# Other SBUF places for the tiles and the weights of a three-layer cross network kernel

## The chip, the cores and the metric

The kernel runs on one core of one Trainium2 chip. The metric is the device time of one execution in microseconds; lower is better.

## The reference

Input `x0` has shape (512, 32, 64): 512 samples, 32 fields, 64 embedding places. Three cross layers follow, each a product of the layer before with `x0`, weighted over both field axes, and the three are summed over the embedding and put through one output column.

```python
def _cin_layer(W, b, xk, x0):
    return jnp.einsum('ohm,bhd,bmd->bod', W, xk, x0) + b[None, :, None]
h1 = _cin_layer(W1, b1, x0, x0)
h2 = _cin_layer(W2, b2, h1, x0)
h3 = _cin_layer(W3, b3, h2, x0)
stacked = jnp.concatenate([h1, h2, h3], axis=1)
pooled = stacked.sum(axis=2)
return pooled @ W_out + b_out
```

Everything is float32.

## The kernel before

**Staging.** The samples are worked through in 8 granules of 64 samples; a granule is 4 chunks (`g` = 0 to 3) of 16 samples, so there are 32 chunks. A chunk is 128 partitions by 1024 columns, held in two halves of 512 columns (`HALVES`, `BANK`). Granule 0 and the last three are written out, granules 1 to 4 run in a loop of two granules a turn (`over_granules`, L160).

**Precision.** Matmuls of the main loop take operands of type fp32r, 4 bytes an element. A float32 value is split into a rounded part and a rest, so a product is three matmuls: rounded tile with rounded weight (L633), rounded tile with weight rest (L634), tile rest with rounded weight (L637). The lines L627 and L628 do the same with `low_hi` and `low_lo` on the four kinds of input stacked in `stack`.

**One chunk on TensorE.** 32 matmuls of 128x512: `roll` C (2, L558), `lows` (4), tiles CC and AC (6 each), `roll` D (2), tiles DD and AD (6 each). The tiles are `t` = CC, DD, AC, AD = 0, 1, 2, 3, and `t` picks a slice of 512 bytes a partition in `w_hi` and `w_lo`. Before each matmul the array is loaded with its 128x128 weights (LDWEIGHTS), written by the compiler, also where two matmuls in a row use the same ones.

**The other engines.** ScalarE squares and rounds (`squared`, `ac_high`, `x_high`, `square_high`, `square_full`) and empties the output (`uv_out`). VectorE makes the products with `x_rep` (L458), the rests of the squares (L463) and the sums over the embedding (L468). GpSimd rounds `z` for tile AD (L270), makes the rests of tiles AC and AD (L274), and in granules 0 to 5 also the rests of the input two granules ahead (`x_low` L257, `sq_low` L262). SyncE's queue moves the input (L189), repeats it over partitions into `x_rep` (L194) and stacks `parts` into `stack` (L202). Tiles `z`, `z_hi`, `z_lo`, `uv` have two slots, used by turns.

**The start.** Weights are loaded, 192 small matmul records (L569, L578) combine W3, W2 and `W_out`, ScalarE copies the result out (L368 to L375), VectorE makes the symmetric weights (`sym`, L482 to L496), and L588 turns them.

**Where the tensors lie.** `sb(name, shape)` (L71) takes SBUF bytes one tensor behind another, in the order of the lines, each at the next multiple of 32 bytes of each partition. The first free such place is byte 16512, which is 8 x 2048 + 128, and `x_all` begins there. From `x_all` to `uv` every tensor's row is a multiple of 4096 bytes, so all of them, and every half of 512 columns (2048 bytes) in them, begin 128 bytes past a multiple of 2048. The sizes of the smaller tensors that follow, summed up, put the matmul weights here:

| operand | bytes past a multiple of 2048, before | after |
|---|---|---|
| `x_all`, `x_rep`, `parts`, `stack`, `z`, `z_hi`, `z_lo`, `uv` and each half in them | 128 | 0 |
| `w_hi`, `w_lo`, slices CC, DD, AC, AD | 1152, 1664, 128, 640 | 0, 512, 1024, 1536 |
| `rolls`, slices C, D | 1664, 128 | 0, 512 |
| `low_hi`, `low_lo` | 1152, 1664 | 1024, 1536 |

Of the kernel before, what the change touches and what calls it, by code (L numbers as in the profile page):

```python
# [8 lines left out]
F32R = mybir.dt.float32r  # L9
# [4 lines left out]
P = 128  # L14
# [9 lines left out]
TILES = 4  # L24
# [34 lines left out]
def build(nc, x, W1, b1, W2, b2, W3, b3, W_out, b_out, turns_in, rolls_in, picks_in, y):  # L59
# [10 lines left out]
    with ExitStack() as ctx:  # L70
        def sb(name, shape, dt=F32):  # L71
            return ctx.enter_context(nc.sbuf_tensor(name, shape, dt))
# [4 lines left out]
        acc = ctx.enter_context(nc.psum_tensor("acc", [P, 4, BANK], F32))  # L77
        sums = ctx.enter_context(nc.psum_tensor("sums", [P, 2, HALVES, BANK], F32))

        x_all = sb("x_all", [P, GRANULES * COLS])  # L80
        x_rep = sb("x_rep", [P, QUADS, COLS])
        parts = sb("parts", [P, 2, KINDS, COLS])
# [2 lines left out]
        z_hi = sb("z_hi", [P, 2, TILES, COLS], F32R)  # L85
        z_lo = sb("z_lo", [P, 2, TILES, COLS], F32R)
        uv = sb("uv", [P, 2, COLS])
        uv_sum = sb("uv_sum", [P, QUADS, GRANULES * BJ])
        x_sum = sb("x_sum", [P, GRANULES * BJ])

        turns = sb("turns", [P, 4, P])
        rolls_f = sb("rolls_f", [P, 2 * P])
        rolls = sb("rolls", [P, 2, P], F32R)
        picks = sb("picks", [P, QUADS + 1, QUADS])

        cols = sb("cols", [P, 8])
# [4 lines left out]
        sym = sb("sym", [P, TILES * QUADS, FIELDS])  # L101
        eight = sb("eight", [P, FIELDS])
        w_sq = sb("w_sq", [P, 2, P])
        w_hi = sb("w_hi", [P, TILES, P], F32R)
        w_lo = sb("w_lo", [P, TILES, P], F32R)
        low_hi = sb("low_hi", [P, P], F32R)
        low_lo = sb("low_lo", [P, P], F32R)
        beta = sb("beta", [P, 2])
        beta_pick = sb("beta_pick", [P, QUADS])
        b23 = sb("b23", [P, P])  # L110
# [610 lines left out]
```

## Time and profile before

| | |
|---|---|
| median of 3 runs | 267.68 us (267.44 to 269.37) |
| the profiled execution's own time | 269.42 us |
| its span, first to last instruction | 267.6 us |
| TensorE busy | 254.8 us, 95% of the span |
| GpSimd busy | 224.5 us, 84% |
| ScalarE busy | 216.0 us, 81% |
| VectorE busy | 202.1 us, 76% |
| DMA moved | 39.67 MB, mean 148 GB/s |

PE is TensorE's matmuls, PEld its weight loads, DVE VectorE, ACT ScalarE, POOL GpSimd, SP SyncE; a trailing q is an engine's instruction queue (its DMA issues). Times are us from the start of the span. The timeline's rows are start, duration, engine, line, operation, output <- inputs, shapes, count; rows with x2 hold two instructions in a row. Matmuls are pipelined and their ends are modelled, so one "lasts" 0.39 us while the next starts 0.23 us after it: the distance between two starts is what counts. The windows view gives the busy time of each engine in a stretch with the number of instructions in brackets, then the granted clock, the share of DMA and GB/s. Idle time of an engine that isn't the bottleneck costs nothing.

### The profile page before, as it was taken

To read this page: it belongs to the slowest core of one execution; us is meant where nothing else is said; L and a number is where in the kernel's file an instruction comes from. 1 tells how busy PE (TensorE), PEld (TensorE's weight loads), DVE (VectorE), ACT (ScalarE), POOL (GpSimd) and SP (SyncE) were. 2 spreads that over 40 slices of the span, in tenths; PEclk is the share of its full clock that TensorE was granted. 3 is DMA by queue.
4 is the path that set the end of the run, shared out by engine and by line. 5 is a ranking of instruction groups with operands and counts; after the bars stand their busy time and mean duration, and the time that the engine had idled before them with its cause. 6 is when DMAs were issued, how large, how long until landed. Compare 5 with 4: busy or idle time off the path is not lost.

```text
span 267.6 us, 3964 instructions
## 1 busy us (share of the span) xinstructions
PE 254.8 (95%) x1246; PEld 212.1 (79%) x1246; DVE 202.1 (76%) x211; ACT 216.0 (81%) x238; POOL 224.5 (84%) x125
## 2 busy tenths in 40 slices
PE   2879999999999999999999999999999999999993
PEld 2778777888888888888888888888888888888882
DVE  0035679878887888978887888788897888888862
ACT  2177578998889988998889888998899888877842
POOL 6324579899989999899989998999989998877760
PEclk9999999999999999999999999999999999999998
DMA  6999799888767767685769676685765576500000
GB/s 138 222 203 206 178 213 221 200 193 200 176 157 158 170 157 168 151 192 127 168 150 210 138 176 157 157 198 129 171 149 113 128 173 149 130 0 0 0 2 0
DMA packets 29951, 39.67 MB, mean 148 GB/s; under 512 B 21216, under 2 KB 21360, under 8 KB 29872
## 3 DMA queue, kind: packets, MB, share of 16 engines
q1 hardware_dynamic: 29184, 38.82, 65.1%
q10 hardware_dynamic: 528, 0.66, 1.1%
q8 instruction: 8, 0.13, 0.2%
q0 software_dynamic: 224, 0.01, 0.1%
q14 instruction: 7, 0.06, 0.1%
HBM read 5.91 MB, written 0.00 MB: 22 GB/s over the span
## 4 chain that ended last, share of the span: by engine, by line
PE 88%; DMA 4%; SPq 2%; ACT 2%; DVE 1%; issue 0%; DVEq 0%
PE acc L633 22%; PE acc L634 22%; PE acc L637 22%; PE sums L558 11%; PE acc L628 5%; PE acc L627 5%; DMA x_all<-x 4%; SPq L209 2%; PE acc L588 1%; ACT x_all L368 1%; SPq L207 1%; DVE uv_sum L544 1%; DVE sym L482 0%; ACT parts L321 0%; ACT parts L324 0%; ACT parts L327 0%
## 5 line engine op out<-in xcount | busy, mean ns | idle before, releaser
L274 POOL TENSOR_TENSOR z_lo<-z,z_hi 128x1024 fp32r<-128x1024 f32 x64 | 154.0, 2409 | 22.3 <-ACT z_hi L343 19.7
L463 DVE TENSOR_TENSOR z_lo<-sums,z_hi 128x1024 fp32r<-128x1024 f32 x64 | 78.1, 1220 | 35.1 <-ACT sums L337 34.7
L633 PE MATMUL acc<-z_hi,w_hi 128*128 128x512 f32 x256 | 100.8, 394 | 0.0
L634 PE MATMUL acc<-z_hi,w_lo 128*128 128x512 f32 x256 | 100.4, 392 | 0.0
L336 ACT ACTIVATE z_hi<-sums 128x1024 fp32r<-128x1024 f32 x62 | 63.7, 1027 | 26.0 <-DVE z L458 26.0
L458 DVE TENSOR_TENSOR z<-sums,x_rep 128x1024 f32<-128x1024 f32 x64 | 77.8, 1216 | 2.5 <-PE sums L558 1.9
L637 PE MATMUL acc<-z_lo,w_hi 128*128 128x512 f32 x256 | 79.1, 390 | 0.0
L337 ACT ACTIVATE sums<-sums 128x1024 f32<-128x1024 f32 x62 | 63.4, 1023 | 0.0
L633 PEld LDWEIGHTS acc<-z_hi,w_hi 128*128 128x128 f32 x256 | 48.6, 190 | 10.3 <-DVE w_lo L503 0.2
L634 PEld LDWEIGHTS acc<-z_hi,w_lo 128*128 128x128 f32 x256 | 48.6, 190 | 10.2
L637 PEld LDWEIGHTS acc<-z_lo,w_hi 128*128 128x128 f32 x256 | 48.0, 188 | 10.0
L558 PE MATMUL sums<-stack,rolls 128*128 128x512 f32 x128 | 40.5, 400 | 0.1
L468 DVE TENSOR_REDUCE uv_sum<-uv 128x1024 f32 (+1 forms) x31 | 37.5, 1209 | 0.0
L349 ACT ACTIVATE uv<-acc,beta 128x1024 f32<-128x1024 f32 x31 | 34.4, 1108 | 0.0
L343 ACT ACTIVATE z_hi<-z 128x1024 fp32r<-128x1024 f32 x32 | 33.6, 1049 | 0.0
L270 POOL CAST z_hi<-z 128x1024 fp32r<-128x1024 f32 x32 | 33.4, 1044 | 0.0
L558 PEld LDWEIGHTS sums<-stack,rolls 128*128 128x128 f32 x128 | 24.0, 192 | 6.1 <-issue 1.0
L628 PE MATMUL acc<-stack,low_lo 128*128 128x512 f32 x64 | 24.9, 389 | 0.0
L627 PE MATMUL acc<-stack,low_hi 128*128 128x512 f32 x64 | 24.9, 389 | 0.0
L257 POOL TENSOR_TENSOR parts<-x_all,parts 128x1024 fp32r<-128x1024 f32 x7 | 16.8, 2402 | 8.2 <-ACT parts L321 8.2
L262 POOL TENSOR_TENSOR parts<-parts 128x1024 fp32r<-128x1024 f32 x7 | 16.9, 2408 | 0.0
L321 ACT ACTIVATE parts<-x_all 128x1024 fp32r<-128x1024 f32 (+1 forms) x8 | 8.4, 1050 | 8.6 <-DMA x_all<-x 8.6
(78 smaller groups left out, 122.9 us busy)
## 6 DMA issues: line engine op xcount, KB each, us to landing
x_rep<-x_all SPq DMA_DIRECT2D x128, 128.0 KB, 2.3
stack<-parts SPq DMA_DIRECT2D x128, 128.0 KB, 2.3
x_all<-x SPq DMA_DIRECT2D x8, 512.0 KB, 4.5
x_all<-W SPq DMA_DIRECT2D x2, 256.0 KB, 4.5
x_all<-W SPq DMA_DIRECT2D x1, 512.0 KB, 11.5
z<-W ACTq DMA_DIRECT2D x1, 256.0 KB, 5.9
turns<-turns_in ACTq DMA_DIRECT2D x1, 256.0 KB, 8.5
rolls_f<-rolls_in ACTq DMA_DIRECT2D x1, 128.0 KB, 7.7
```

The lines of the kernel that those rows point to most:

```text
L274: nc.gpsimd.tensor_tensor(z_lo[:, s, t, :], z[:, s, t - AC, :], z_hi[:, s, t, :].bitcast(F32), ALU.subtract).then_inc(LO[t], 1)
L336: nc.scalar.activation(z_hi[:, s, t, :], bank, ACT.Square).then_inc(rounded, 1)
L337: nc.scalar.activation(bank, bank, ACT.Square).then_inc(whole, 1)
L458: nc.vector.tensor_tensor(z[:, s, t - AC, :], flat(sums[:, t - AC, :, :]), x_rep[:, ng, :], ALU.mult).then_inc(ac_done if t == AC else ad_ ...
L463: nc.vector.tensor_tensor(z_lo[:, s, t, :], flat(sums[:, t, :, :]), z_hi[:, s, t, :].bitcast(F32), ALU.subtract).then_inc(LO[t], 1)
L468: nc.vector.tensor_reduce(uv_sum[:, g, bass.ds(G * BJ, BJ)], uv[:, s, :].rearrange("p (j d) -> p j d", d=EMB), AX_X, ALU.add).then_inc(sum ...
L558: mm = nc.tensor.matmul(sums[:, t, h, :], rolls[:, t, :], stack[:, g, h * BANK:(h + 1) * BANK], start=True, stop=True)
L627: nc.tensor.matmul(out(h), low_hi[:], cut, start=start, stop=False)
L628: mm = nc.tensor.matmul(out(h), low_lo[:], cut, start=False, stop=False)
L633: nc.tensor.matmul(out(h), w_hi[:, t, :], cut, start=start, stop=False)
L634: nc.tensor.matmul(out(h), w_lo[:, t, :], cut, start=False, stop=False)
L637: return nc.tensor.matmul(out(h), w_hi[:, t, :], z_lo[:, s, t, h * BANK:(h + 1) * BANK], start=False, stop=t == AD)
```

## The change

A tensor of 1920 bytes a partition that nobody uses is put first, so that `x_all` and all behind it move up by 1920 bytes, and the five weight tensors are taken from their lines further down and put right behind `uv`. No instruction is added, removed, reordered or resized; only addresses differ. The small tensors behind move as well.

```diff
+        sb("unused", [P, 480])
         x_all = sb("x_all", [P, GRANULES * COLS])
...
         uv = sb("uv", [P, 2, COLS])
+        w_hi = sb("w_hi", [P, TILES, P], F32R)
+        w_lo = sb("w_lo", [P, TILES, P], F32R)
+        rolls = sb("rolls", [P, 2, P], F32R)
+        low_hi = sb("low_hi", [P, P], F32R)
+        low_lo = sb("low_lo", [P, P], F32R)
         uv_sum = sb("uv_sum", [P, QUADS, GRANULES * BJ])
...
-        rolls = sb("rolls", [P, 2, P], F32R)
...
-        w_hi = sb("w_hi", [P, TILES, P], F32R)
-        w_lo = sb("w_lo", [P, TILES, P], F32R)
-        low_hi = sb("low_hi", [P, P], F32R)
-        low_lo = sb("low_lo", [P, P], F32R)
```

## Rows read from the trace of the kernel before

**Rows 1.** The page: busy time and instructions by engine, then the closing chain's shares.

```profile
PE 254.8 (95%) x1246; PEld 212.1 (79%) x1246; DVE 202.1 (76%) x211; ACT 216.0 (81%) x238; POOL 224.5 (84%) x125
...
PE 88%; DMA 4%; SPq 2%; ACT 2%; DVE 1%; issue 0%; DVEq 0%
```

**Rows 2.** The timeline of PE in one steady chunk and the next's start.

```profile
102.87 0.62 PE L558 MATMUL sums<-stack,rolls 128*128 128x512 f32 x2
103.32 0.39 PE L627 MATMUL acc<-stack,low_hi 128*128 128x512 f32 x1
103.55 0.39 PE L628 MATMUL acc<-stack,low_lo 128*128 128x512 f32 x1
...
104.23 0.39 PE L633 MATMUL acc<-z_hi,w_hi 128*128 128x512 f32 x1
104.45 0.39 PE L634 MATMUL acc<-z_hi,w_lo 128*128 128x512 f32 x1
...
105.59 0.39 PE L633 MATMUL acc<-z_hi,w_hi 128*128 128x512 f32 x1
105.81 0.39 PE L634 MATMUL acc<-z_hi,w_lo 128*128 128x512 f32 x1
...
107.40 0.39 PE L633 MATMUL acc<-z_hi,w_hi 128*128 128x512 f32 x1
107.63 0.39 PE L634 MATMUL acc<-z_hi,w_lo 128*128 128x512 f32 x1
...
108.76 0.39 PE L633 MATMUL acc<-z_hi,w_hi 128*128 128x512 f32 x1
108.99 0.39 PE L634 MATMUL acc<-z_hi,w_lo 128*128 128x512 f32 x1
...
110.12 0.61 PE L558 MATMUL sums<-stack,rolls 128*128 128x512 f32 x2
```

**Rows 3.** The timeline of PE near the start of the first chunk.

```profile
27.15 0.63 PE L634 MATMUL acc<-z_hi,w_lo 128*128 128x512 f32 x1
...
29.71 0.46 PE L634 MATMUL acc<-z_hi,w_lo 128*128 128x512 f32 x1
30.01 0.39 PE L633 MATMUL acc<-z_hi,w_hi 128*128 128x512 f32 x1
```

**Rows 4.** The timeline of PE at the end of the last chunk.

```profile
261.43 0.39 PE L637 MATMUL acc<-z_lo,w_hi 128*128 128x512 f32 x1
261.65 0.28 PE L697 MATMUL sums<-w,b 128*128 128x4 f32 x2
```

**Rows 5.** Weight loads grouped by line and shape: count, busy us, mean ns.

```profile
L633 PEld LDWEIGHTS acc<-z_hi,w_hi 128*128 128x128 f32 x256 | 48.6, 190 | 10.3 <-DVE w_lo L503 0.2
L558 PEld LDWEIGHTS sums<-stack,rolls 128*128 128x128 f32 x128 | 24.0, 192 | 6.1 <-issue 1.0
L627 PEld LDWEIGHTS acc<-stack,low_hi 128*128 128x128 f32 x64 | 12.0, 188 | 2.5
```

**Rows 6.** Windows: a steady granule's stretch, and a late one.

```profile
102.00:131.00 29.00, 29.00 (x129) 23.91 (x128) 24.34 (x25) 26.05 (x28) 27.78 (x15) 1.00 0.73 163
218.00:247.00 29.00, 29.00 (x130) 24.01 (x129) 24.97 (x26) 23.50 (x25) 23.84 (x13) 1.00 0.34 76
```

**Rows 7.** POOL: a timeline row with its wait, and L274's range of durations.

```profile
108.06 2.41 POOL L274 TENSOR_TENSOR z_lo<-z,z_hi 128x1024 fp32r<-128x1024 f32 x1 [0.90 <-ACT z_hi L343]
...
L274 POOL TENSOR_TENSOR z_lo<-z,z_hi x58: 2396/2408/2427, 43.0 to 249.2; 128x1024 fp32r<-128x1024 f32 x58
```

**Rows 8.** The timelines of the start: small matmuls on PE, loads awaited by ACT.

```profile
15.04 7.30 PE L578 MATMUL acc<-v_w,x_all 64*64 64x49 f32 x64 [2.98 <-DVE v_w L476]
...
12.40 1.06 ACT L321 ACTIVATE parts<-x_all 128x1024 fp32r<-128x1024 f32 x1 [7.09 <-DMA x_all<-x]
...
17.36 1.06 ACT L321 ACTIVATE parts<-x_all 128x1024 fp32r<-128x1024 f32 x1 [1.51 <-DMA x_all<-x]
```

## The prediction

> **What bounds the kernel now.** I read the page's busy times and its closing chain first: the chain is PE for 88%, and PE is busy for 95% of the span [rows 1]. Next I read PE's timeline in the steady part, start by start. From one chunk's first `roll` to the next chunk's is 110.12 - 102.87 = 7.25 us for 32 matmuls, 0.2266 us each, and each start stands 0.22 to 0.23 us behind the last, whichever line it is [rows 2]. The windows of 29 us, about one granule of four chunks, show PE busy for all 29.00 us at granted clock 1.00, with GpSimd at 27.78 and ScalarE at 26.05 us behind it [rows 6]. So from about 30 us to the last chunk's end at 261.65 us TensorE paces the kernel, and what a change is worth is its effect on the 0.2266 us between two starts.
>
> How many of these are there? The program has 32 x 32 = 1024 matmuls of 128x512. Four `roll`s and eight of L633 and L634 stand before 30.01 us, which leaves 1012. 1012 x 0.2266 = 229.3 us, and 30.01 to 261.65 is 231.6 us [rows 3, 4]; the other 2.3 us are the small matmuls of `turn_late` and a few early gaps. One nanosecond more or less per matmul is therefore 1.01 us.
>
> The first chunk shows the same matmul at the lower clock. From 27.15 to 29.71 us there are six intervals, 2.56 us, 0.4267 us each, which is 512 columns at 1.2 GHz with nothing on top; from 30.01 us on the spacing is that of the upper level, 2.4 GHz (the windows view gives 1.00 for this early stretch too, so I go by the spacing) [rows 3]. Half of 0.4267 is 0.2133 us. The steady matmul takes 0.0133 us more than 512 columns need. Those 13.3 ns, 32 columns' worth, are all that a better place can take from a matmul: 1012 x 0.0133 = 13.5 us.
>
> **The change, part by part.** It adds and removes no instruction, DMA, wait or queue entry, so there is no term for issue. What is left is whether an access takes another time at another place.
>
> *The weights against the tiles.* TensorE reads weights while it streams a tile. Before, with the tiles at 128 bytes past a multiple of 2048, the weights stand 1024 (CC), 1536 (DD), 0 (AC) and 512 (AD) bytes from the tiles' place within 2 KB, `rolls` 1536 and 0, `low_hi` and `low_lo` 1024 and 1536. After, the same four distances are dealt out anew: 0, 512, 1024, 1536 for the tiles, 0 and 512 for `rolls`, 1024 and 1536 for the lows. The trace of before already has all four, and none stands out: CC from 104.23, AC from 105.59, DD from 107.40 and AD from 108.76 us each have 0.22 or 0.23 us to their second start, and the lows at 103.32 and 103.55 likewise [rows 2]. The loads take 188 to 192 ns whichever tensor they read [rows 5]. So this part is worth 0, from both sides, and it holds for loss as for gain: at distance 0, where the two reads would collide if they could, there were 8 of 32 matmuls before (tile AC and `roll` D) and there are 8 of 32 after (tile CC and `roll` C).
>
> *The tiles against each other.* `x_all` to `uv` all move by the same 1920 bytes, so their distances are kept. A collision between TensorE's reads and the writes of ScalarE, VectorE, GpSimd or DMA to those tiles would be the same after, and there is hardly one to see: with all of them busy the matmuls keep their step [rows 2, 6]. Worth 0.
>
> *The tiles' own start, 128 to 0 bytes past a multiple of 2 KB.* Here the trace has no second place to compare with: every streamed half in the loop begins at 128. The bounds are the 13.3 ns above for a gain, and, for a loss, the same 13.3 ns as the only size that a place-dependent run-in could have in these rows. What speaks for the full gain is one coincidence: 128 bytes are 32 elements, and 32 columns at 2.4 GHz are 13.3 ns. If TensorE fetched from the boundary below and threw the first 128 bytes away, that would be the surplus exactly. What speaks for nothing is that the surplus is absent at the lower clock [rows 3]: thrown-away columns that went through the array would cost 26.7 ns there. They would have to be lost in a fetch that alone bounds the upper level, and then a fixed start-up of each fetch explains the rows equally well, and needs no boundary. A unit that wastes 128 bytes at the head must also be at least 256 bytes wide and yet waste nothing at the tail, where the half ends 128 bytes past a boundary too. I take 0, nearer to the fixed start-up, and keep both ends.
>
> The Trainium skill (SBUF — State Buffer, Door 1: The DMA port swizzle) says that SBUF is read in lines of 16 bytes and that a penalty comes with crossing to a new line. Both 128 and 0 are multiples of 16, so by that rule the number of lines is the same and the change is worth nothing. No row here shows a line's size.
>
> *The other engines.* GpSimd, ScalarE, VectorE and DMA read and write the moved tiles too. None sets PE's pace. GpSimd is the nearest: in a steady granule it waits once, 0.90 us [rows 7]. Its ten long operations a granule would each have to grow by 0.09 us (from 2.41) before PE waited for it; L274 itself varies by only 2396 to 2427 ns over 58 executions [rows 7]. Hidden, worth 0.
>
> *The start.* Until 22.3 us the core loads and combines weights. ScalarE waits for the first input to 12.40 and for the second to 17.36 us, and the second wait, 1.51 us, is in the shadow of the 64 records of L578 that run from 15.04 to 22.34 us [rows 8]. A DMA that wrote an aligned row faster could move only the wait for the first input and what leads to L578. The wait before L578 is 2.98 us, so at most 3 us and, as the inputs come from HBM, I take 0.
>
> The sum is 0 on the profiled span of 267.6 us, whose own time is 269.42. That execution is 1.74 us above the median of 267.68, at the top of the runs shown; with a change of 0 I predict the median, **267.7 us**, with 266.3 to 269.4 as the likeliest case's own range.
>
> **The rivals.**
>
> *A. The surplus is the misplaced start (faster).* All matmuls step by 0.2133 us. The full 13.5 us don't come out, because GpSimd is next. In granules 0 to 5 it has ten long operations and can follow only until its wait of 0.90 us is used up: 6 x 0.90 = 5.4 us [rows 7]. In the last two granules `x_low` and `sq_low` are gone and it is busy for 23.84 of 29 us [rows 6]; there the 256 matmuls gain in full, 256 x 0.0133 = 3.4 us. Together 8.8 us: 258.9 us. With some of GpSimd's slack lost to waits on ScalarE (26.05 of 29 us busy) I put this case at 260 us, 258.5 to 263; were only half the surplus gone (6.7 us), GpSimd would still bind in the first six granules, and the sum is 5.4 + 1.7: 260.6. Below 0.90 us a granule, that is 7 ns a matmul, the gain comes through whole, 1.01 us per ns. Chance 0.23. The Trainium skill (TensorE: Matmul & The Clock Gate, Back-to-back issue gap) gives 215.7 ns for 512 columns of bf16 at the upper clock. Its value at the lower clock, exactly 512 columns, agrees with 0.4267 us here; its upper one is 11 ns under this kernel's 226.6. If that is what a well-placed operand reaches, the sum is 5.4 + 256 x 0.011 = 8.2 us, 259.5 us, by that page; it is a figure for 2-byte elements, so the trace neither bears it out nor denies it.
>
> *B. A start on the boundary is worse (slower).* Mechanism: the first fetch of a streamed half and the first of its weights now begin on multiples of 512 bytes or 2 KB together, and one waits for the other. At its price of one more surplus, 1012 x 0.0133 = 13.5 us, the time is 281.2 us; it decides, over 1%, from 2.7 / 1.012 = 2.6 ns a matmul. Against it stands the distance 0 that tile AC and `roll` D have already with no cost [rows 2]; for it only that the absolute place 0 was never tried. Chance 0.07.
>
> *C. The start is shortened by faster DMA writes.* Up to 3 us as above, 264.7 us at the end; but L578 must have its weights as well, and those come from HBM. Chance 0.03, most of it within 1%.
>
> **How the numbers follow.** Nothing changes: 0.67. A: 0.23, B: 0.07, C: 0.03. A measurement of this kernel can tell about 1% from no change, 2.7 us. Faster by over 1% is A and a third of C, 0.24; slower 0.07; within 1% 0.69. The range takes in the likeliest case and reaches into A far enough that what is left out is the better half of A and B, about 0.19: 261.0 to 270.0.
>
> **What would show it.** Steady starts of PE 0.2266 us apart and a chunk of 7.25 us after: the step on the surplus was right. Starts at 0.213 to 0.216 us in the last two granules, with GpSimd's wait of 0.90 us gone in the earlier ones: A. Starts above 0.229 us, alike in all lines: B; above it in tile CC and `roll` C alone: the distance to the weights counts after all. First `roll` before 22.0 us: C. Loads of 188 to 192 ns and L274 at 2.41 us should stay. What would make me wrong is a fetch wider than 128 bytes, which no row of before can exclude.

## The result, and the profile after

| | before | after |
|---|---|---|
| median of 20 runs | 268.08 us | 266.55 us |
| ratio of the runs | | 0.9938, 95% interval 0.9921 to 0.9954 |
| span of the profiled execution | 267.6 us | 265.3 us |

The change saves 1.5 us, 0.6%. One of the 20 runs before took 888.05 us; the ratio leaves it out. The saving is inside the predicted range and within 1%, but the forecast was of no change at all, and the interval excludes that.

The steady part first. PE's timeline of the kernel after, in the same chunk as [rows 2]; lines are two further down in the file:

```profile
102.40 0.61 PE L560 MATMUL sums<-stack,rolls 128*128 128x512 f32 x2
102.85 0.39 PE L629 MATMUL acc<-stack,low_hi 128*128 128x512 f32 x1
103.08 0.39 PE L630 MATMUL acc<-stack,low_lo 128*128 128x512 f32 x1
...
105.12 0.39 PE L635 MATMUL acc<-z_hi,w_hi 128*128 128x512 f32 x1
105.35 0.39 PE L636 MATMUL acc<-z_hi,w_lo 128*128 128x512 f32 x1
...
109.65 0.62 PE L560 MATMUL sums<-stack,rolls 128*128 128x512 f32 x2
```

A chunk takes 109.65 - 102.40 = 7.25 us, as before; the loop has gained nothing. The windows view and the form row of GpSimd's L276 (L274 before) answer to [rows 6, 7]:

```profile
102.00:131.00 29.00, 29.00 (x130) 23.92 (x129) 24.33 (x25) 26.10 (x27) 27.78 (x15) 1.00 0.71 163
...
L276 POOL TENSOR_TENSOR z_lo<-z,z_hi x57: 2389/2411/2436, 46.0 to 248.7; 128x1024 fp32r<-128x1024 f32 x57
```

GpSimd's 27.78 of 29 us and 2.41 us an operation are those of before. So the saving is ahead of the loop, and the DMA queues show a difference. Page part 3 of the kernel before, then of the kernel after (queue, packets, MB, share of 16 engines' span; q10 carries ScalarE's DMA issues, W1, `rolls_f` and `turns` among them):

```profile
q1 hardware_dynamic: 29184, 38.82, 65.1%
q10 hardware_dynamic: 528, 0.66, 1.1%
```

```profile
q1 hardware_dynamic: 29184, 38.82, 64.0%
q10 hardware_dynamic: 528, 0.66, 0.9%
```

The same packets, less time. These are shares of two single executions; what makes them shorter is shown further down, by e5 and e6. Here is where the start differs. ScalarE's timeline after; the two rows of L323 answer to [rows 8]:

```profile
12.58 1.06 ACT L323 ACTIVATE parts<-x_all 128x1024 fp32r<-128x1024 f32 x1 [7.26 <-DMA x_all<-x]
...
15.98 1.06 ACT L323 ACTIVATE parts<-x_all 128x1024 fp32r<-128x1024 f32 x1
...
22.55 0.49 ACT L370 ACTIVATE x_all<-acc 64x384 f32<-64x384 f32 x1 [1.22 <-PE acc L580]
```

Before, ScalarE waited for the second granule's input until 17.36 us. In the profile after, it doesn't wait for it at all, and further down it waits 1.22 us for TensorE instead.

**One trap in comparing these two profiles.** Their spans differ by 2.3 us, but 1.8 us of it is the last DMA, of `y`. VectorE's L548 starts at 263.74 us before and ends the span 3.9 us later; after, L550 starts at 263.24 and the end comes 2.1 us later. The other profiles have 2.1 us at old places (e0, e2, e6, e9, e13, e16) and at new ones, except e10 and e11 with 3.8 and 3.6 us at old and new places. So the long last DMA goes with no place, and the two profiles show only 0.5 us of the change.

### The profile page after: what moved, and what is told of

Its sections match the earlier page's. It is cut to its first block, busy times and chain, and to the rows that moved or that the text cites. A ratio compares the mean times of both kernels' runs of the same rounds, so it can differ in the third digit from the quotient of the medians.

```text
span 265.3 us, 3964 instructions
## 1 busy us (share of the span) xinstructions
PE 254.1 (96%) x1246; PEld 211.1 (80%) x1246; DVE 202.1 (76%) x211; ACT 216.2 (81%) x238; POOL 224.6 (85%) x125
## 4 chain that ended last, share of the span: by engine, by line
PE 91%; DMA 4%; DVE 2%; ACT 2%; SPq 1%; issue 0%; DVEq 0%
PE acc L639 22%; PE acc L635 22%; PE acc L636 21%; PE sums L560 11%; PE acc L629 5%; PE acc L630 5%; DMA x_all<-x 4%; PE acc L580 3%; PE acc L590 1%; SPq L209 1%; DVE uv_sum L546 1%; DVE parts L475 0%; DVE sym L484 0%; ACT parts L323 0%; ACT z_hi L345 0%
## 5 line engine op out<-in xcount | busy, mean ns | idle before, releaser
L276 POOL TENSOR_TENSOR z_lo<-z,z_hi 128x1024 fp32r<-128x1024 f32 x64 | 154.0, 2411 | 23.1 <-ACT z_hi L345 20.5
L635 PE MATMUL acc<-z_hi,w_hi 128*128 128x512 f32 x256 | 100.1, 391 | 0.3 <-DVE w_lo L505 0.2
L635 PEld LDWEIGHTS acc<-z_hi,w_hi 128*128 128x128 f32 x256 | 48.2, 188 | 11.1 <-DVE w_lo L505 0.6
L323 ACT ACTIVATE parts<-x_all 128x1024 fp32r<-128x1024 f32 (+1 forms) x8 | 8.4, 1048 | 7.3 <-DMA x_all<-x 7.3
```

Of the source, the lines that this page charges most:

```text
L276: nc.gpsimd.tensor_tensor(z_lo[:, s, t, :], z[:, s, t - AC, :], z_hi[:, s, t, :].bitcast(F32), ALU.subtract).then_inc(LO[t], 1)
L635: nc.tensor.matmul(out(h), w_hi[:, t, :], cut, start=start, stop=False)
```

## The experiments

"Old places" means `x_all` 128 bytes past a multiple of 2 KB, as before. Ratios are to the kernel before, each with its 95% interval. Comments in the diffs are this document's, and some lines are shortened (`...`).

**e0_same_places.** One empty line more in the file, nothing else.

> The kernel before, with one empty line more, so that its places and instructions are the same. It measures what two programs alike differ by, and gives a second profile of the old places. Every theory: ratio 1.000 within 0.2%. Theory S (the gain is made in the start and the end of the kernel, by DMAs at better places): x_all begins 128 bytes past a multiple of 256 here, so the page's share of the ACT queue's DMAs (q10) stays at 1.1% as in the profile before, against 0.9% after. Theory L (luck: the two single profiles differ by when TensorE's clock rose, 30.0 against 27.1 us, and by the last DMA, 3.2 against 1.4 us): this profile may well have a rise near 27 us or a last DMA of 1.4 us, with nothing changed.

Measured: 1.0004 (0.9979 to 1.0028). The span is 265.9 us, 1.7 us under the first profile of the same program, with the last DMA at 2.1 us. Alike programs agree; single spans don't.

**e1_filler_alone and e2_weights_alone.** The two halves of the change.

```diff
+        sb("unused", [P, 480])                      # e1 only
         x_all = sb("x_all", [P, GRANULES * COLS])
...
         uv = sb("uv", [P, 2, COLS])
+        w_hi, w_lo, rolls, low_hi, low_lo           # e2 only, moved up from below
```

> The unused tensor of 1920 bytes alone; the weights stay on their old lines, now 1024 and more bytes past a multiple of 2 KB but at multiples of 128 (w_hi at 1024 past 2048). Theory S: the whole gain is here, ratio 0.994 (266.4 us), because all DMA targets and sources from x_all to turns are at multiples of 512 bytes. Theory W (it is the weights' place, or both together): 1.000. Steady PE starts 0.2267 us apart in either.

Measured: 0.9921 (0.9890 to 0.9951), 265.96 us.

> The five weight tensors right behind uv, no unused tensor: everything from x_all to uv keeps its place 128 bytes past a multiple of 2 KB. Theory S: nothing, ratio 1.000 within 0.2%, as no DMA touches the weights. Theory W: 0.994 or part of it.

Measured: 1.0007 (0.9987 to 1.0028). The whole gain is the filler's; the weights' places are worth nothing.

**e3_at_256 and e9_at_192.** Other fillers, 128 and 64 bytes.

```diff
+        sb("unused", [P, 32])     # e3; [P, 16] in e9
         x_all = sb("x_all", [P, GRANULES * COLS])
```

> An unused tensor of 128 bytes in place of 1920: the tiles begin 256 bytes past a multiple of 2 KB, a multiple of 256 but not of 512. Theory S in the form that DMA packets pay for a start off a multiple of 256 bytes: the same gain as the filler of 1920, ratio 0.994. If 512 bytes or 2 KB are what counts: 1.000. Steady PE starts 0.2267 us apart.

Measured: 0.9949 (0.9926 to 0.9972).

> An unused tensor of 64 bytes: the tiles begin 192 bytes past a multiple of 2 KB, on 64 but not on 256. Theory S in the form that a start off a multiple of 256 bytes costs: as the kernel before, ratio 1.000 within 0.25%, and packets of the first loads as slow as before (ACT queue's share 1.0 to 1.1%). If the tiles' odd place at 128 alone was bad, or any move helps: 0.994.

Measured: 1.0011 (0.9987 to 1.0034). A start at 256 bytes past 2 KB gains, one at 192 doesn't. With the start at 0 (e1) that is two multiples of 256 that gain and two other starts, 128 and 192, that don't; more were not tried. So a multiple of 256 bytes is enough. The Trainium skill (DMA: Bandwidth & Descriptors, How a descriptor splits into AXI transactions) says that a transaction must start at a multiple of 256 bytes and that a descriptor starting elsewhere costs extra beats. It says so of reads; the runs here agree on the boundary, and what pays for it here are packets that are written to SBUF.

**e5_x_all_moved and e6_rest_moved.** Which tensors count.

```diff
+        sb("unused", [P, 480])                      # e5
         x_all = sb("x_all", [P, GRANULES * COLS])
+        sb("unused_too", [P, 32])                   # e5; in e6 ("unused", [P, 480]) stands here alone
         x_rep = sb("x_rep", [P, QUADS, COLS])
```

> The unused tensor of 1920 bytes before x_all and one of 128 bytes behind it: x_all, which takes the input, W2 and W3, begins at a multiple of 2 KB, everything from x_rep on keeps a start 128 bytes past one (turns, rolls_f and W1 in z among them). Theory S by packets: the 128 packets of 256 bytes a DMA engine that bring the first input cost some 5 ns less each, 0.7 us, and those of turns and rolls_f some 0.5 us together; so about half the gain, ratio 0.997 to 0.9975. If only the input's packets count, 0.994. Theory R (what counts is anything behind x_all, such as the copies to x_rep and stack): 1.000.

Measured: 0.9945 (0.9922 to 0.9969).

> The unused tensor of 1920 bytes behind x_all: the opposite. x_all stays 128 bytes past a multiple of 2 KB, all from x_rep on begins at a multiple of it or of 512 bytes. Theory S by packets: the smaller half, ratio 0.9975 to 0.998. If only the input counts: 1.000. Theory R: 0.994.

Measured: 1.0018 (0.9994 to 1.0042). It is `x_all` alone, the target of the input's loads (and of W2 and W3). I had expected some of the gain from `turns` and `rolls_f`: a miss, and so is Theory R. The other readers of `x_all`, which moved with it, keep their times: ScalarE's first operation takes 1.06 us and the W2 matmuls 7.3 us in every profile. What differs is the DMAs' rate. The DMA view of 8 to 10 us, e6, then e5:

```profile
DMA packets 1194, 0.59 MB, mean 296 GB/s; under 512 B 1031, under 2 KB 1057, under 8 KB 1185
q10 hardware_dynamic: 173, 0.29, 53.2%
```

```profile
DMA packets 1205, 0.70 MB, mean 351 GB/s; under 512 B 1048, under 2 KB 1052, under 8 KB 1180
q10 hardware_dynamic: 150, 0.27, 35.4%
```

In this window the six profiles of old places in the table below have 259 to 296 GB/s and the five of new ones 349 to 365, without overlap. q10's own targets (W1, `rolls_f`, `turns`) lie at new places in e6 and at old ones in e5, and yet its packets are the shorter ones in e5. So they go with the place of `x_all`, whose loads run at the same time, and not with their own.

**e7_extra_loads_old and e8_extra_loads_new.** More of the suspected packets.

```diff
+            for k in range(QUADS):
+                sp.dma_start(x_rep[:, k, :] ..., x_dram[k + 2]).then_inc(extra_in, 16)
             load_x(0, x0_in)
...
+            sp.wait_ge(extra_in, 16 * QUADS)
             sp.wait_ge(x0_in, 16)
```

> The old places with four more loads of a granule of the input, 512 KB each in packets of 256 bytes, into the four slots of x_rep ahead of the first load of x_all; the copies to x_rep wait for them. They are not used; they delay the start. Each DMA engine gets 512 packets more. Theory S (packets off a multiple of 256 bytes take some 25 ns against 19): 512 x 25 = 12.8 us more, about 280.5 us. The other theories give no difference between this kernel and the next beyond the 1.6 us that the filler gives without the loads.

Measured: 277.01 us, 1.0363 (1.0334 to 1.0392).

> The same four loads with the unused tensor of 1920 bytes in front. Theory S: 512 x 19 = 9.7 us more than the filler alone, about 276 us, so that this kernel is 4 to 5 us faster than the one before it. If the packets' place is worth nothing and the gain lies elsewhere: 1.6 us faster.

Measured: 274.19 us, 1.0235 (1.0208 to 1.0263), 2.8 us under e7. The direction is right, the size smaller than the 4 to 5 us expected. The DMA view of 12 to 17 us has, but for one packet, only these of 256 bytes; e7, then e8:

```profile
DMA packets 4345, 1.12 MB, mean 224 GB/s; under 512 B 4344, under 2 KB 4344, under 8 KB 4344
...
q1 hardware_dynamic: 4344, 1.10, 118.3%
```

```profile
DMA packets 5049, 1.29 MB, mean 258 GB/s; under 512 B 5048, under 2 KB 5048, under 8 KB 5048
...
q1 hardware_dynamic: 5049, 1.29, 114.8%
```

A share above 100% means that packets overlap on an engine. So there are two prices. One packet lasts 16 engines x 5 us x 1.183 / 4344 = 21.8 ns at old places and 16 x 5 x 1.148 / 5049 = 18.2 ns at new ones, 3.6 ns less. But an engine gets through one every 16 x 5 us / 4344 = 18.4 ns and every 15.8 ns, 2.6 ns less, and it is this that moves a landing. Both come from one window of one execution each, and shorter windows scatter: 230 against 232 GB/s from 12 to 14 us, 220 against 276 from 14 to 17 us. The timelines also say why the difference between the kernels is not larger. ScalarE and PE of e7, then of e8:

```profile
21.78 1.06 ACT L325 ACTIVATE parts<-x_all 128x1024 fp32r<-128x1024 f32 x1 [16.47 <-DMA x_all<-x]
...
24.42 7.29 PE L582 MATMUL acc<-v_w,x_all 64*64 64x49 f32 x64 [12.53 <-DVE v_w L480]
```

```profile
18.10 1.06 ACT L326 ACTIVATE parts<-x_all 128x1024 fp32r<-128x1024 f32 x1 [12.79 <-DMA x_all<-x]
...
22.20 7.33 PE L583 MATMUL acc<-v_w,x_all 64*64 64x49 f32 x64 [10.28 <-DMA x_all<-W]
```

The first input comes 3.7 us earlier, but the W2 matmuls only 2.2 us: in e8 they wait for W2 itself. 640 packets an engine stand before the end of the first input here, so 3.7 us are 5.8 ns a packet, over twice the 2.6 ns of the window; the direction is shown, the price only within this factor.

**e10_long_rows_old and e11_long_rows_new.** The second granule's input in fewer, longer packets. The rows then hold the elements in another order, so these two kernels leave out the right order of the second granule and serve for timing alone.

```diff
-            load_x(1, x_in)
+            sp.dma_start(x_cols(1), x....rearrange("(G p c) -> G p c", p=P, c=COLS)[1]).then_inc(x_in, 16)
```

> Old places; the second granule's input is loaded in rows of 4096 bytes, 1024 packets instead of 2048 x 256 bytes, so that its elements are in another order. Read from eight profiles: the symmetric weights begin at the later of two times, 0.94 us after the last record of the W2 matmuls starts, or 5.69 us after ScalarE gets the second input. With the old places the second input came at 17.4 to 17.9 us and was the later one in four of five. Theory X (the gain is made by the second input's coming early enough): this kernel, with the second input at 16 us, gains what the new places gain, ratio 0.995 to 0.997. Theory F (the first input, which the edit leaves alone, makes the gain): 1.000.

Measured: 1.0040 (1.0018 to 1.0063).

> The same load in rows of 4096 bytes with the unused tensor of 1920 bytes in front. Theory X: no more than e10 or little more, ratio 0.994, within 0.2% of e10, since the second input is early in both. Theory F: 0.994 against e10's 1.000.

Measured: 0.9993 (0.9968 to 1.0019). At old places the edit gained nothing, it lost 0.4%, and new places still bring about 0.5%. Theory X in its strict form, that an early second input alone makes the gain, is not borne out, but the test was not clean. In e10's profile the first input came at 13.64 us, later than in any other with the normal loads, and the W2 matmuls at 16.28 us; whether the long packets got in its way or that was this execution, one profile can't say. Both profiles also have the long last DMA of 3.8 and 3.6 us, 1.5 us more than the others; if the timed runs had it too, it covers the loss of both kernels, which no run here shows. What the pair does show is that ScalarE's wait for the second input isn't the whole: in both profiles `sym` begins 7.9 us after the W2 matmuls, later than the second input would allow, and the places still bring their 1.4 us by the medians.

**e12_copies_first.** Filler and one reordering on VectorE, a try at a faster version.

```diff
+            dve.wait_ge(v_done, 1)            # with its two copies of v_w2, moved up from below
+            ...
             dve.wait_ge(x_hi_done, 1)
             nc.vector.tensor_tensor(parts[:, 0, 1, :]..., x_cols(0), parts[:, 0, 0, :], ALU.subtract)...
```

> The filler of 1920 bytes and one reordering: VectorE's two small copies of v_w2, which the W2 matmuls wait for, go ahead of the 1.2 us subtraction for the first input. The W2 matmuls then begin when W2 has landed (about 14.4 us) and not at 15.2 to 15.5. With the second input early, by theory X the start shortens by that, some 0.6 us: ratio 0.990, 265.4 us. If the second input bounded the start in the new places as well, 0.992 as the filler alone.

Measured: 0.9930 (0.9907 to 0.9952), 265.93 us against e1's 265.96. No gain beyond the filler's can be seen. Its W2 matmuls began 2.15 us after the first input, and not 2.64, so at most 0.5 us was to be had.

**e13_warm_old and e14_warm_new.** Two unused matmuls fill TensorE's wait ahead of the W2 matmuls.

```diff
             mm.then_inc(v_done, 1)
+            for _ in range(2):
+                nc.tensor.matmul(sums[:, 1, 0, :], w3_sb[:, 0:P], w3_sb[:, 0:BANK], start=True, stop=True)
```

> Old places; two 64x512 float32 matmuls without use are put on TensorE between the W3 and the W2 records, in the 3 us in which it waits for the copies of v_w2. They are to bring the clock's rise ahead of the first roll in old and new places alike. If the rise comes early (W2 records 0.055 us apart instead of 0.11), the symmetric weights begin 5.69 us after the second input arrives, about 23.2 us, and the first chunk's matmuls run at the upper level: some 0.5 us less than before by theory C (part of the place's gain is the earlier rise of the clock), ratio 0.997. If the clock stays low: 1.000 or a little slower for the inserted work.

Measured: 267.68 us, 0.9992 (0.9973 to 1.0011).

> The same two matmuls with the unused tensor of 1920 bytes in front. If the rise comes early in both, what is left between this kernel and e13 is the DMAs' part alone, and ScalarE's chain from the second input (16.1 against 17.5 us on the mean of the profiles) sets the start in both: 1.4 us between them, 265 us here. Theory C with the clock's part taken away from a gain that is bound by the first input: 0.3 to 1.0 us between them. If the clock doesn't rise early: 1.6 us between them as before.

Measured: 267.49 us, 0.9991 (0.9972 to 1.0009). **The gain of the places is gone.** The edit was meant for the clock of the W2 matmuls, and failed at that, since their records kept the 0.11 us spacing. It did something more useful. PE of e13, then of e14:

```profile
11.86 3.78 PE L572 MATMUL sums<-x_all 64*128 64x512 f32 x4
15.56 7.33 PE L580 MATMUL acc<-v_w,x_all 64*64 64x49 f32 x64
```

```profile
11.76 3.78 PE L573 MATMUL sums<-x_all 64*128 64x512 f32 x4
15.47 7.34 PE L581 MATMUL acc<-v_w,x_all 64*64 64x49 f32 x64
```

The extra work keeps TensorE busy until 15.5 us, later than the inputs would, so the W2 matmuls start at 15.5 us in both, whenever the first input comes (12.06 us in e13, 11.45 in e14). Everything after that is alike within 0.1 us up to the fifth `roll` (31.30 and 31.20 us). The timed difference is 0.1 us, known to 0.2 us by the scatter, and the twelve runs of each spread over 0.8 and 0.6 us only (267.17 to 267.97, 267.13 to 267.76), where e0's spread over 2.8 and e1's over 2.4. Pinning that one start takes away both the gain and most of the scatter. Measured against the table below, the pin costs the new places 0.9 us at the W2 matmuls, at `sym` and at the fifth `roll` alike. The old places lose 0.6 us at the W2 matmuls and 0.2 at `sym`, but are 0.4 us ahead at the fifth `roll`: TensorE's clock rose earlier in e13 (last slow load of weights at 27.14 us) than in any of the six (29.2 us or later). The extra matmuls may have done that, so the pin removes not only the DMAs' part of the gain but perhaps the clock's part as well.

**e16_old_again and e17_filler_again.** One more profile each of the old places and of the filler alone.

> The kernel before once more for one more profile of its start. Expected from those of old places so far: first input at 11.8 to 12.9 us, second at 17.4 to 17.9, the last load of weights at the lower clock at 29.2 us or later, PE's fifth roll at 31.4 us or later.

Measured: first input 12.24, second 17.90, last slow weight load 30.23, fifth `roll` 32.03 us.

> The unused tensor of 1920 bytes alone once more, for one more profile of its start. Expected from those of new places so far: first input at 11.3 to 12.9 us, second at 14.9 to 17.0, the last load of weights at the lower clock at 26.2 to 27.2 us, PE's fifth roll at 31.1 us or earlier. If the clock's later rise was luck and not the place, this one or the old one may break the pattern.

Measured: first input 11.11, second 14.91, last slow weight load 24.86, fifth `roll` 29.31 us. Both keep to their side of the pattern; e17 is a little earlier than any before it.

## The start, read from eleven profiles

The timelines give these times in us: the two inputs on ScalarE (L321 of the kernel before), the start of the W2 matmuls (L578), of the symmetric weights (L482), and of PE's fifth `roll` (L558), from which on all eleven take 230.0 to 230.1 us to the start of the last 128x512 matmul.

| `x_all` | profile | 1st input | 2nd input | W2 matmuls | `sym` | 5th `roll` |
|---|---|---|---|---|---|---|
| old | before | 12.40 | 17.36 | 15.04 | 23.05 | 31.39 |
| old | e0 | 12.93 | 17.56 | 15.56 | 23.51 | 31.50 |
| old | e2 | 12.23 | 17.89 | 14.87 | 23.57 | 32.52 |
| old | e6 | 11.84 | 17.43 | 14.47 | 23.11 | 31.46 |
| old | e9 | 12.27 | 17.72 | 14.90 | 23.41 | 31.52 |
| old | e16 | 12.24 | 17.90 | 14.88 | 23.59 | 32.03 |
| new | after | 12.58 | 15.98 | 15.21 | 23.14 | 30.91 |
| new | e1 | 12.83 | 17.03 | 15.46 | 23.41 | 31.12 |
| new | e3 | 11.25 | 14.85 | 13.88 | 21.82 | 29.69 |
| new | e5 | 11.96 | 16.40 | 14.63 | 22.58 | 30.36 |
| new | e17 | 11.11 | 14.91 | 13.75 | 21.67 | 29.31 |
| | mean old - mean new | 0.37 | 1.81 | 0.37 | 0.85 | 1.46 |

1.46 us at the fifth `roll` agrees with the timed gain of 1.5 us. By the scatter of the rows this difference of means has a standard error of 0.4 us, so the closeness is in part luck. It builds up in three steps.

1. **The first input, 0.4 us.** The W2 matmuls begin 2.63 to 2.67 us after it in all eleven rows. By the rate in e7 and e8 the 128 packets an engine should save 128 x 2.6 ns = 0.33 us. The rows alone can't tell 0.37 us from nothing, since its standard error is 0.4 us too; that all of it comes from the places is argued from e7 and e8.
2. **The second input, 0.5 us more.** `sym` begins at the later of two times: 7.9 us after the W2 matmuls begin, or 5.7 us after the second input. At old places the second is the later one in five of six rows, by up to 0.8 us; at new ones never. How the second input gains as much as 1.8 us (standard error 0.4) is not settled: the 256 packets an engine make 0.7 at 2.6 ns each. W2's load, which goes into `x_all` between the two inputs, may have a part, and so may the loads of q10.
3. **TensorE's clock, 0.6 us more.** From the first L633 to the fifth `roll` it is 4.52 to 5.43 us at old places and 4.18 to 4.41 at new ones. PE of e16 and of e17 there (L633 of the kernel before is L635 in e16, L634 in e17):

```profile
27.10 0.77 PE L635 MATMUL acc<-z_hi,w_hi 128*128 128x512 f32 x1
...
29.80 0.63 PE L635 MATMUL acc<-z_hi,w_hi 128*128 128x512 f32 x1
30.23 0.57 PE L636 MATMUL acc<-z_hi,w_lo 128*128 128x512 f32 x1
30.64 0.40 PE L635 MATMUL acc<-z_hi,w_hi 128*128 128x512 f32 x1
```

```profile
25.13 0.48 PE L634 MATMUL acc<-z_hi,w_hi 128*128 128x512 f32 x1
25.44 0.40 PE L635 MATMUL acc<-z_hi,w_lo 128*128 128x512 f32 x1
...
26.54 0.50 PE L634 MATMUL acc<-z_hi,w_hi 128*128 128x512 f32 x1 [0.24 <-DVE w_lo L504]
```

In e16 the matmuls stand 0.43 us apart, which is the spacing of 1.2 GHz, until 30.2 us; in e17 they are at the upper level from the second one on and then wait for VectorE. In the eleven profiles the last slow load of weights was at 29.2 us or later at old places and at 27.14 us or earlier at new ones. The place itself is hardly the cause: with the W2 matmuls pinned at 15.5 us the last slow load was at 27.14 us (old, e13) and 27.90 us (new, e14), the old places first. It mostly goes with the earlier start, but e0 and e1, whose steps up to the first L633 stand within 0.1 us of each other but for the second input (17.56 and 17.03 us), still had their last slow load at 29.3 and 26.6 us. What decides it is open, and with it whether this third step would hold its size in more profiles. The first two rest on five and six single executions; the first input alone scatters by 1.1 us at old places and by 1.7 us at new ones. The sum of the three is what the timed runs confirm; how it divides is an estimate.

## Why the prediction was right or wrong

- *Sum for the loop, 0:* right. 7.25 us a chunk before and after, and the same time from the fifth `roll` to the last 128x512 matmul, 230.0 to 230.1 us, in all eleven profiles. The surplus of 13.3 ns over 512 columns isn't the place: it is there at 0, 128, 192 and 256 bytes past 2 KB. The coincidence of 128 bytes with 32 columns was one.
- *The weights against the tiles, 0:* right, shown by e2 (1.0007). Reading the four distances out of the old trace was enough.
- *The tiles among each other and the other engines, 0:* right. L276 still takes 2.41 us.
- *The start, 0:* **this is the step that failed**, in two places. First, I wrote that ScalarE's wait for the second input lay in the shadow of the W2 matmuls. There was no shadow to speak of: 17.36 + 5.69 us is the 23.05 us at which `sym` began, and the W2 matmuls alone would have let it begin at 15.04 + 7.94 = 22.98. The chain of the kernel before runs through the second input; I read it only for its shares by engine. Three of its pieces (start, duration, what):

```profile
17.36 1.06 ACT parts L321
20.34 0.49 ACT x_all L368
23.05 1.16 DVE sym L482 x2
```

Second, I gave the DMAs' writes no price because the data come from HBM. Most of the start's packets have 256 bytes, and at 128 bytes past a multiple of 256 each one took 21.8 ns and not 18.2. In place of 0 the runs showed 1.46 us at the fifth `roll`: 0.4 by the first input, 0.5 more by the second, 0.6 by TensorE's clock, whose cause stays open. In the pair of profiles before and after themselves neither of the first two shows: `sym` begins 0.1 us later in the kernel after, and the 0.5 us between them come in the clock's step.
- *Rival A (260 us) and rival B (281 us):* neither happened. A's bound on GpSimd was not put to the test. One sum in A is wrong: with half the surplus gone, 6.7 ns a matmul, the first six granules gain 768 x 0.0067 = 5.1 us, less than GpSimd's 5.4, so it would not bind there; that case is 6.7 us, 261.0.
- *Rival C, faster DMA writes at the start:* the cause is this one, with 1.5 us, half of the 3 us that I gave as its end. Its path was only part of it: the wait for the first input, which C goes by, makes 0.4 us. Its chance of 0.03 was far too small. Its sign was a bad one: the first `roll`, which was to come before 22.0 us, came at 22.27 us before and 22.44 after, and in e6, which gains nothing, at 21.70. I had put against C that L578 waits for W2. In the kernel before it waits for the first input, by way of VectorE; W2, issued at 2.92 us with 11.5 us to landing, had come 0.6 us earlier. At new places W2 is nearer: in e1 and e5 the trace names it as what ended the wait, though the start stands 2.63 and 2.67 us after the first input as in the other rows, and in e8 and e12 it alone ends it.
- *The reference time:* right to sum against the median and not the profiled 269.42 us; that execution had the last DMA of 3.9 us.

## What to carry to other kernels

When only places change, list every reader and writer of the moved tensors, and price the DMAs first: put the target of loads with short rows at a multiple of 256 bytes, which here made a packet 17% shorter (21.8 to 18.2 ns), the start's loads faster (259 to 296 against 349 to 365 GB/s from 8 to 10 us) and the kernel 0.6% faster. Ask of each wait in the start not how long it is but when its successor begins, and add up the chain behind it: a shadow counts only if that sum ends earlier than its cover. To show that a gain runs through one start, pin that start with idle work in both kernels and see whether the gain is gone; look at the clock as well, since the idle work may change it.

## What the runs showed of the hardware that I had not expected

- Packets of 256 bytes into SBUF took 21.8 ns at 128 bytes past a multiple of 256 and 18.2 ns at a multiple (e7, e8, 12 to 17 us: 224 and 258 GB/s, or one every 18.4 and every 15.8 ns an engine).
- The packets of another queue got shorter with them: q10's took 53.2% of 16 engines' time from 8 to 10 us in e6 (173 packets, 0.29 MB) and 35.4% in e5 (150 packets, 0.27 MB), though its own targets were the ones moved in e6.
- A 128x512 fp32r matmul at 2.4 GHz keeps a step of 0.2266 us whatever the four tried places of its streamed operand.
- The last DMA, 2 KB of `y`, ended 2.1 us after its last producer started in fifteen of eighteen profiles and 3.6 to 3.9 us in three (before, e10, e11), at old and new places alike.
